# Routing weights behind the scatters, register loads in groups of six, 2 KB stores, and two gathered tiles moved between layers

## What was changed

The product of routing scores and inverse sums (`weigh_gpsimd`) is taken out of `route_gpsimd`; in the expert layers it now follows the last scatter of the first half. Experts' numbers are loaded into TensorE's registers at quads 0, 4, 10, 16 and 22 of each half (16, 24, 24, 24 and 24 registers) and not at every fourth quad (16 each), and `snap` takes the register over (`donate`) in place of a second one. A partition's four result rows go to four neighbouring rows of `slots_out` (one piece of 2 KB) and not to rows 128 apart (four of 512 B); VectorE works out the matching gather indices (`send.back`). The first expert layer gathers six tiles of the second half, not four; of the late tiles, now two, one is gathered ahead of `cut_max` (before: three of four).

```diff
@@ expert layer, GpSimd; the same call stands behind route_gpsimd in both attentions
             rest_of(route_gpsimd(pool, env, n1, q1, sends[1], 1))
             rest_of(rows)
+            weigh_gpsimd(pool, q1, sends[1])
             rest_of(scatter_rows(pool, env, sends[1], 1))
@@ route_gpsimd
-    for _ in range(14):
-        yield
+def weigh_gpsimd(pool, q, send):
     pool.wait_ge(q.inv_ready, 1)
     pool.tensor_tensor(send.weighted[:, :, :], q.masked[:, :, :],
                        q.inv[:, :].rearrange("p (t o) -> p t o", o=1).to_broadcast([P, TB, E]),
                        ALU.mult).then_inc(q.weighted_ready, 1)
-    yield
@@ banded attention, GpSimd
             copy_v(0, 0)
-            for j in late[:3]:
+            for j in late[:1]:
                 gather_tile(pool, env, j, rows_back[j], gathered[j])
             cut_max(0, 0)
-            for j in late[3:]:
+            for j in late[1:]:
                 gather_tile(pool, env, j, rows_back[j], gathered[j])
@@ dispatch_vector, at its end
+    dve.wait_ge(send.index_ready, 1)
+    dve.tensor_scalar(send.within[:, :, :], send.index[:, :, :], P - 1, 2, ALU.bitwise_and,
+                      ALU.logical_shift_left).then_inc(send.step, 1)
+    done(dve.tensor_scalar(send.back[:, :, :], send.index[:, :, :], 7, 3, ALU.logical_shift_right, ALU.bitwise_and))
...
+    done(dve.tensor_tensor(send.within[:, :, :], send.within[:, :, :], send.back[:, :, :], ALU.bitwise_or))
+    done(dve.tensor_scalar(send.back[:, :, :], send.index[:, :, :], 0x7FFFFE00, None, ALU.bitwise_and))
+    dve.tensor_tensor(send.back[:, :, :], send.back[:, :, :], send.within[:, :, :], ALU.bitwise_or).then_inc(send.back_ready, 1)
@@ sizes
-EARLY = 4
-GROUP = 4
+EARLY = 6
+GROUPS_OF_QUADS = {0: 4, 4: 6, 10: 6, 16: 6, 22: 6}
@@ gather_tile
-            ap=env.sends[j // TB].index[:, j % TB, k:k + 1].bitcast(U32), axis=0)).then_inc(done, 16)
+            ap=env.sends[j // TB].back[:, j % TB, k:k + 1].bitcast(U32), axis=0)).then_inc(done, 16)
@@ expert layer, TensorE
-            registers = [[pe.alloc_register(f"{tag}_expert{i}_{j}") for j in range(4 * GROUP)] for i in range(2)]
-                handles = registers[i // GROUP % 2]
-                pe.load(handles, sends[b].expert[0:1, 4 * g:4 * g + 4 * GROUP])
-                for j, h in enumerate(handles):
-                    of_block[4 * i + j] = pe.snap(h, min_val=0, max_val=(E - 1) * 2 * P)
+                many = 4 * GROUPS_OF_QUADS[g]
+                blocks = range(4 * i, 4 * i + many)
+                handles = [pe.alloc_register(f"{tag}_expert{j}") for j in blocks]
+                pe.load(handles, sends[b].expert[0:1, 4 * g:4 * g + many])
+                for j, h in zip(blocks, handles):
+                    of_block[j] = pe.snap(h, donate=True, min_val=0, max_val=(E - 1) * 2 * P)
...
-                if g % GROUP == 0:
+                if g in GROUPS_OF_QUADS:
                     weights_of(i)
@@ expert layer, ScalarE's store
-                act.dma_start(env.slots_out[b][g * CH:(g + 1) * CH, :].rearrange("(a p) c -> p a c", p=P),
+                act.dma_start(env.slots_out[b][g * CH:(g + 1) * CH, :].rearrange("(p a) c -> p a c", p=P),
                               rows_out[i % OUT_RING].rearrange("p (a c) -> p a c", a=4)).then_inc(stored[i % OUT_RING], 16)
```

More of the change, by code:

```diff
@@ L286, in _ @@
             rest_of(route_gpsimd(pool, env, n1, q1, send, 0))
+            weigh_gpsimd(pool, q1, send)
         @block.tensor
@@ L1641, in send_buffers @@
     send.base, send.below, send.under = sb("base", [P, E], BF16), sb("below", [P, 1]), sb("under", [P, E])
+    send.back, send.within = sb("back", [P, TB, 8], I32), send.count[:, :].rearrange("p (t k) -> p t k", t=TB)
     send.row_f, send.expert = sb("row_f", [1, P]), sb("expert", [1, P], I32)
@@ L1648, in dispatch_semaphores @@
     (send.high_ready, send.low_ready, send.counted, send.step, send.base_ready, send.ranked, send.below_ready,
-     send.turned, send.place_ready, send.index_ready, send.expert_ready) = (semaphore(nc, env, f"{tag}_{n}") for n in (
+     send.turned, send.place_ready, send.index_ready, send.expert_ready, send.back_ready) = (semaphore(nc, env, f"{tag}_{n}") for n in (
         "high_ready", "low_ready", "counted", "step", "base_ready", "ranked", "below_ready", "turned", "place_ready",
-        "index_ready", "expert_ready"))
+        "index_ready", "expert_ready", "back_ready"))
 def dispatch_tensor(pe, env, q, send, bank):
@@ L1709, in dispatch_vector @@
     dve.tensor_copy(send.expert[:, :], send.row_f[:, :]).then_inc(send.expert_ready, 1)
+    dve.wait_ge(send.index_ready, 1)
+    dve.tensor_scalar(send.within[:, :, :], send.index[:, :, :], P - 1, 2, ALU.bitwise_and,
+                      ALU.logical_shift_left).then_inc(send.step, 1)
+    done(dve.tensor_scalar(send.back[:, :, :], send.index[:, :, :], 7, 3, ALU.logical_shift_right, ALU.bitwise_and))
+    steps[0] += 1
+    dve.wait_ge(send.step, steps[0])
+    done(dve.tensor_tensor(send.within[:, :, :], send.within[:, :, :], send.back[:, :, :], ALU.bitwise_or))
+    done(dve.tensor_scalar(send.back[:, :, :], send.index[:, :, :], 0x7FFFFE00, None, ALU.bitwise_and))
+    dve.tensor_tensor(send.back[:, :, :], send.back[:, :, :], send.within[:, :, :], ALU.bitwise_or).then_inc(send.back_ready, 1)
+    dve.wait_ge(send.back_ready, 1)
     yield
@@ L2250, in gather @@
             def gather(j):
+                if j == TB:
+                    pool.wait_ge(sends[1].back_ready, 1)
                 if j % TB == 0:
```

## The computation

```python
E, K, G, TG, INTER = 64, 6, 8, 4, 64
shared = silu(x @ sg_w.T) * (x @ su_w.T) @ sd_w.T
scores = sigmoid(x @ gate_w.T) + gate_bias
group_scores = scores.reshape(T, G, E // G).max(axis=-1)
_, sel_groups = lax.top_k(group_scores, TG)            # 4 of 8 groups
masked_scores = scores * mask_of(sel_groups)
topk_w, topk_i = lax.top_k(masked_scores, K)           # 6 of 64 experts
topk_w = topk_w / (topk_w.sum(axis=-1, keepdims=True) + 1e-08)
comb = zeros((T, E)).at[arange(T)[:, None], topk_i].add(topk_w)
h = silu(einsum('th,eih->eti', x, eg_w)) * einsum('th,eih->eti', x, eu_w)
routed = einsum('eti,ehi,te->th', h, ed_w, comb)
x = x + shared + routed
```

## Baseline

| | |
|---|---|
| median of 3 runs | 1252.51 us (1250.56 to 1256.79) |
| the profiled execution's own time | 1260.94 us |
| its span | 1259.2 us |
| TensorE (PE) matmuls busy | 854.9 us, 68% |
| VectorE (DVE) busy | 783.8 us, 62% |
| ScalarE (ACT) busy | 587.8 us, 47% |
| GpSimd (POOL) busy | 539.9 us, 43% |
| expert loop of the second layer | quads from 1016.19 us, last store landed about 1189 us |
| share of the 16 DMA engines, 1100 to 1140 us | 0.99 |
| gathers of the second layer's second half | 1189.81 to 1250 us, 48 in a row |

### Its profile

The page is one execution under the profiler, slowest core; times in us unless marked ns, Lnnn a source line. Parts: engine busy times, 40 slices in busy tenths (PEclk is TensorE's granted clock), DMA queues, the critical chain, the costliest instruction groups (busy, mean ns, idle before and its releaser), DMA issues. The chain is left out here.

```text
span 1259.2 us, 21810 instructions
## 1 busy us (share of the span) xinstructions
PE 854.9 (68%) x6782; PEld 447.1 (36%) x6782; DVE 783.8 (62%) x2500; ACT 587.8 (47%) x1011; POOL 539.9 (43%) x569
## 2 busy tenths in 40 slices
PE   6769999999999632577876327789963158778500
PEld 4212222222223321466765102335432046667300
DVE  8689999999976535333465438667743434356422
ACT  2637777787878310355555103444431036555400
POOL 4134643431002464771374752001245577047375
PEclk8759999999999855778887655878685678887755
DMA  6800453265111530799996422220052199899521
GB/s 197 222 26 1 106 139 89 85 149 139 48 55 38 219 142 28 167 216 198 187 227 164 119 67 63 75 58 27 3 226 107 33 187 220 190 207 221 152 60 48
DMA packets 266395, 154.48 MB, mean 123 GB/s; under 512 B 152112, under 2 KB 252080, under 8 KB 265520
## 3 DMA queue, kind: packets, MB, share of 16 engines
q1 hardware_dynamic: 162584, 74.35, 25.6%
q10 hardware_dynamic: 91416, 53.55, 15.9%
q0 software_dynamic: 12288, 25.19, 6.8%
HBM read 50.73 MB, written 72.55 MB: 98 GB/s over the span
## 5 line engine op out<-in xcount | busy, mean ns | idle before, releaser
L427 ACT ACTIVATE Aatt_prob<-Aatt_st 128x1024 f32<-128x1024 f32 x256 | 247.7, 1022 | 67.4 <-PE Aatt_st L313 66.4
L495 DVE TENSOR_REDUCE Aatt_mx<-Aatt_sc 128x1 f32<-128x512 f32 x439 | 273.2, 684 | 7.9 <-PE Aatt_sc L300 7.5
L300 PE MATMUL Aatt_sc<-ks,qs 48*128 48x512 bf16 x496 | 153.3, 407 | 28.7 <-DVE Aatt_mx L495 12.5
L325 PE MATMUL Aatt_pv<-Aatt_prob,vg 128*32 128x512 f32 x1024 | 139.0, 615 | 0.4 <-ACT Aatt_prob L427 0.4
L1893 POOL DMA_INDIRECT M2ex_rows_back<-slots_out,send_index x96 | 91.7, 956 | 86.8 <-DMA slots_out<-vn 58.1
L1727 POOL DMA_INDIRECT slots_in<-send_row,send_index x96 | 95.6, 995 | 54.5 <-issue 39.7
L313 PE MATMUL Aatt_st<-qs,ks 51*128 51x512 bf16 x512 | 105.7, 389 | 4.1 <-ACT Aatt_prob L427 3.0
L300 PEld LDWEIGHTS Aatt_sc<-ks,qs 48*128 48x128 bf16 x496 | 36.2, 94 | 201.0 <-DVE Aatt_mx L495 168.3
L853 DVE CUSTOM_DVE_ANT_0 Batt_sc<-Batt_sc,mask 128x160 f32<-128x160 f32 (+1 forms) x256 | 75.5, 348 | 50.9 <-PE Batt_sc L669 50.1
L1727 POOL DMA_INDIRECT slots_in<-qs,send_index x96 | 92.8, 967 | 29.3 <-issue 29.3
L1893 POOL DMA_INDIRECT M1ex_rows_back<-slots_out,send_index x72 | 69.4, 965 | 79.0 <-DMA slots_out<-vn 56.4
(11 more groups left out here) (516 smaller groups left out, 2082.9 us busy)
## 6 DMA issues: line engine op xcount, KB each, us to landing
slots_out<-vn ACTq DMA_DIRECT2D x112, 256.0 KB
slots_in<-zero ACTq DMA_DIRECT2D x14, 1024.0 KB, 5.3
u<-second SPq DMA_DIRECT2D x4, 2048.0 KB, 14.2
first<-split_cut SPq DMA_DIRECT2D x6, 704.0 KB, 6.5
M1ex_first<-first SPq DMA_DIRECT2D x1, 4096.0 KB, 14.4
M2ex_first<-first SPq DMA_DIRECT2D x1, 4096.0 KB, 13.4
qs<-stack SPq DMA_DIRECT2D x32, 96.0 KB
ks<-stack SPq DMA_DIRECT2D x30, 96.0 KB
```

Of the source, the lines that this page charges most:

```text
L300: mm = pe.matmul(sc_bank(n, i), queries, ks[k][rows, jp, h * CH:(h + 1) * CH], start=True, stop=kind != "excess")
L325: mm = pe.matmul(pv[32 * j:32 * j + 32, :], vg[k][:, kc, j, :], prob[(2 * s + j % PAIR) % 4][:, j // PAIR, :], start=kc == 0, stop=kc == T ...
L427: act.activation(prob[e % 4][:, :, :].rearrange("p a c -> p (a c)"), st[pr][:, :, :].rearrange("p a c -> p (a c)"), ACT.Exp, scale=SCALE). ...
L495: ins = dve.tensor_reduce(mx[k][:, m, h:h + 1], scores, AX.X, ALU.max)
```

## A guess before measuring

The span was taken as a chain of stages, each part priced where it acts: 1252.5 - 29 (weighing) - 14 (registers) - 1 (stores) + 2.5 (gathers) + 2 (index arithmetic) = 1213 us, 8 in 10 between 1199 and 1227.

## On the chip

Change in run time: -3.8%.

The changed kernel takes 1203.46 us (median of 3 runs, 1199.04 to 1214.53) against 1252.51 us: ratio 0.962, 95% interval 0.951 to 0.973, so about 49 us faster. The profiled execution has a span of 1201.7 us (before: 1259.2 us). Two of the eleven runs of the kernel before that lie beside the last two experiments are slow ones, over 1.5% above its fastest, and are left out of medians and ratios.

The account below looks back on a forecast made before the run.

Parts of the forecast that it names:

- Weighing behind the scatters: Both expert layers, ahead of the loop: first rows reach TensorE earlier, 14.5 us saved a layer, 29 us for both.
- Register loads: Gate/up matmuls of the expert loops: fewer exposed loads and dropped register copies save 7 us a layer, 14 us for both.
- 2 KB stores: Expert stages' transfers: a quarter of the pieces makes room for the shorter period; 1 us saved, for the last landings.
- Strongest way to end slower: Register cost grows with count, transfers cap the expert loops, tail's 15 us stay, attention regains little: 1262 us; slower 0.03.
- Gathers: First expert layer's end gains 15 us, banded attention's cut of the maxima gets back about 12.5 us: net 2.5 us lost.
- Index arithmetic: VectorE in each attention: working out the gather indices adds about 1 us each, 2 us in the sum.

Follow-up runs that it names:

- the last two experiments: Old gathers put back in the changed kernel: 1201.63 us, ratio 0.957; weighing alone moved behind the scatters in the kernel before: 1219.96 us, ratio 0.974.

## Looking back

### Why the prediction held

The forecast was 1213 us, between 1199 and 1227 us, and faster with a chance of 0.92; measured were 1203.46 us, ratio 0.962 (0.951 to 0.973). The main cause of the gain is the one it put first, the wait of GpSimd for the routing sums ahead of scatters that don't need them: taking that wait away, and nothing else, made the kernel 33 us faster (interval 24 to 42 us), where the whole change gave 49 us. Two smaller terms, for the register loads and the stores, were too small, and one, for the gathers, had by the traces the wrong sign.

- **Weighing behind the scatters: forecast 29 us, main cause.** GpSimd had stood 13.8 and 13.9 us in the two expert layers for the routing sums, with 20 scatters behind it in program order that needed none of them, while TensorE waited 23.2 us for the rows of those scatters. Moved alone in the old kernel it gave 33 us (interval 24 to 42 us), 28.6 us of them in the two stretches ahead of the first gate/up matmul; put back alone in the new kernel it cost 22 us of total and 32 us in those stretches. All of the shift counted, since TensorE still waits 9.3 us for rows in the second layer: VectorE's dispatch (the working out of the slots) ends 7 us before they come and isn't the later of the two.
- **Register loads: forecast 14 us, measured about 19 us in the loops.** The forecast took 7 us a layer, a middle between a cost by the load and a cost by the register, with the dropped copies of the registers as an extra of no size. It read the 31.5 us of "issue" a layer as loads of 2.4 us each; in that trace the load itself takes 1.96 us at the median, so the 2.4 us held the copies as well (two behind each load, 0.13 to 0.19 us long). The runs sized both parts, copies and number of loads: with the copies put back alone the loops were 6.2 us longer each, with loads for four quads put back alone 3.1 and 3.4 us. The copies, which the forecast named in half a sentence, are two thirds of this term (12.4 of 18.9 us). The cost is neither fixed nor by the register alone: a load of 16 took 1.63 us at the median, in the kernel with mostly 24 a load it took 2.17 us. In the second layer the four exposed loads fewer are 2.5 us of waiting (22.3 to 19.8 us), where the loop differed by 3.4 us.
- **2 KB stores: forecast 1 us, about 4 us.** They were to count at the last landings only. With 512 B stores put back alone both loops grew, by 2.6 and 1.6 us, little more than such loops differ without it (148.6 to 150.2 us), without a wait for rows: the register loads beside them took 2.38 us and not 2.17 us at the median, and the share of the DMA engines in the loops was 1.05 and 1.04, with 2 KB stores 0.99 and 1.00. In the total (1201.52 us) this can't be seen.
- **Strongest way to end slower.** It said that the transfers would cap the rate. They don't: in its middle the new loop waits for rows for 0.3 us at most, the old loop with the earlier start not at all, and the new loop with 512 B stores not at all, though the DMA engines were busy for a share of 0.98 and more of all these loops.
- **Gathers: forecast 2.5 us lost, about 4 us won by the rows, nothing that the totals resolve.** The 15 us at the end of the first expert layer (measured 15.5, and 14.3 us back when undone) and the 12.5 us at the first cut of the maxima in banded attention (12.3) were right. Missed was what hangs on the late tiles: combined earlier, they let the second half's projections be stored earlier (the first of these stores 39.9 us after the first cut and not 49.3 us), and the wait for its first keys in attention fell from 7.2 to 2.2 us. Behind the first cut attention became 7.6 us shorter at the same granted clock, 0.74. With the gathers put back the wait for keys was 6.7 us again, in a total of 1201.63 us (ratio 0.957, 0.952 to 0.963) that is no different from the changed kernel's.
- **Index arithmetic: forecast 2 us lost.** On VectorE its five operations take 1.1 us in each attention of the changed kernel (420.87 to 421.97 us and 889.50 to 890.60 us). The first expert layer's first shared matmul came 0.8 us later, at 427.6 us. In two traces without this arithmetic it came at 424.4 and 426.8 us, in six with it at 426.2 to 428.0 us, so 1 us more up to that matmul fits and isn't shown; for the second attention it can't be separated.

By stages this is about 29 us for the weighing and 24 us for the loops (copies 12, fewer loads 6, stores 4; parts undone one at a time, so they need not add up exactly). Together with some 4 us for the gathers they explain the 57.5 us between the two profiled spans. The medians differ by 49 us; the profiled execution of before was 8.4 us over its median. Banded attention ran at nearly the same granted clock in both, 0.71 and 0.72. What the rows leave open is a few microseconds of it: the same instructions took 167.1 and 170.0 us in two traces at 0.81.

### What to carry to other kernels

GpSimd's queue ran in the order of its program: one wait of 13.84 us in it held back 20 scatters that needed none of it. Ask of every wait in a queue what stands behind it and needs none of it, and price the answer by the wait that ends last on the consumer's side (here TensorE's for rows, 23.22 us before and 9.31 us after). Where a queue pauses for registers, count the instructions between the load and the first use before making the groups larger: over both loops the copies put back cost 12.4 us, the smaller groups put back 6.5 us. When gathers move from one stage to another, follow the data they deliver and not only the engine that they occupy: here TensorE's wait for keys fell from 7.20 to 2.17 us.

### What the runs showed of the hardware

- The clock granted to TensorE in banded attention differs between executions of the same instructions, from 0.67 to 0.81 of full speed as the mean of the stretch in five traces here, and the stretch takes 183.1 us at 0.67, 176.7 us at 0.72 and 167.1 to 170.0 us at 0.81. Single executions of the same instructions lay up to 16.0 us apart in this one stretch, so stages that a change doesn't touch have to be compared at the same clock, or left out.
- A load of registers on TensorE took 1.10 us at its shortest and 1.63 to 2.38 us at the median of a trace. With smaller pieces in a store that has no data in common with it, the loads of mostly 24 took 2.38 us at the median beside 512 B, in one trace, and 2.15 to 2.23 us in four traces beside 2 KB.
- A share of 0.98 to 1.05 for the DMA engines didn't mean that TensorE waited for them: in the 15 of 16 expert loops of the eight traces that had that share its waits for rows, once started, came to 0.4 us a loop at most.
